# Copying the repeated value rows of batches 4 to 7 on VectorE at step 6 instead of on ScalarE at steps 7 and 8

### What does this kernel compute?

```python
STRIDES = [1, 1, 2, 2, 2, 2, 4, 4, 4, 4, 8, 8, 8, 8, 16, 16]
def hepos_attention(x, Wqkv, bqkv, Wout, bout):
    qkv = x @ Wqkv + bqkv
    q, k, v = jnp.split(qkv, 3, axis=-1)
    ...
    for h, stride in enumerate(STRIDES):
        k_s = k[:, h, ::stride, :]
        v_s = v[:, h, ::stride, :]
        scores = jnp.einsum('bqd,bkd->bqk', q[:, h], k_s) * scale
        attn = jax.nn.softmax(scores, axis=-1)
        outs.append(jnp.einsum('bqk,bkd->bqd', attn, v_s))
    ...
    return out @ Wout + bout

attn_out = hepos_attention(x, Wqkv, bqkv, Wout, bout)
h = layer_norm(x + attn_out, gamma, beta)
ffn = jax.nn.relu(h @ W1 + b1) @ W2 + b2
return layer_norm(h + ffn, gamma, beta)
```

### Which lines change?

The four copies into `xk` of batches 4 to 7 leave ScalarE, where two stood at the end of step 7 and two at the end of step 8, and are issued all four on VectorE at the end of its step 6, behind the normalisation of batch 1's output. They wait there for the copy of the turned rows (`copied`). What is copied, the semaphore and its count are the same.

```diff
     def scalar(act):
-        def repeated(h, of):
-            for reps, stride, keys, at in of:
-                act.activation(free(xk[:, HB * h, at:at + 1], [[XK, HB], [keys, reps], [1, keys]]),
-                               free(xnT_all[:, HT * h:HT * h + 1], [[P, HB], [0, reps], [stride, keys]]),
-                               ACT.Copy).then_inc(S[f"xk{h}_ready"], 1)
...
                 if n == QK_AT:
                     queries_and_keys_out(1)
-                if n in (QK_AT + 1, QK_AT + 2):
-                    repeated(1, REPEATED[2 * (n - QK_AT - 1):2 * (n - QK_AT - 1) + 2])
                 if n == OT0:
                     out_out(0)
...
     def vector(dve):
-        def repeated(of):
-            dve.wait_ge(*normed("copied", 1))
+        def repeated(h, of):
+            dve.wait_ge(*normed("copied", h + 1))
             for reps, stride, keys, at in of:
-                dve.tensor_copy(free(xk[:, 0, at:at + 1], [[XK, HB], [keys, reps], [1, keys]]),
-                                free(xnT_all[:, 0:1], [[P, HB], [0, reps], [stride, keys]])).then_inc(S["xk0_ready"], 1)
+                dve.tensor_copy(free(xk[:, HB * h, at:at + 1], [[XK, HB], [keys, reps], [1, keys]]),
+                                free(xnT_all[:, HT * h:HT * h + 1], [[P, HB], [0, reps], [stride, keys]])).then_inc(
+                    S[f"xk{h}_ready"], 1)
...
             if u >= REPEAT_AT:
-                repeated(REPEATED[2 * (u - REPEAT_AT):2 * (u - REPEAT_AT) + 2])
+                repeated(0, REPEATED[2 * (u - REPEAT_AT):2 * (u - REPEAT_AT) + 2])
...
                 if n >= 4 and n % 2 == 0:
                     normalised(n // 2 - 2)
+                if n == QK_AT:
+                    repeated(1, REPEATED)
                 if n == OT0 + 1:
                     with_y(0)
```

### Where does the old version spend its time?

One profiled execution on the slowest core, in us unless ns is written; L12 is line 12 of the kernel. 1 busy time (PEld: TensorE's weight loads), 2 busy tenths in 40 slices (PEclk: granted clock), 3 DMA queues, 4 the chain that ended last, 5 costly groups with the idle time before them and its releaser, 6 DMA issues. The chain is left out here.

```text
span 556.6 us, 9788 instructions
## 1 busy us (share of the span) xinstructions
PE 499.6 (90%) x3268; PEld 358.3 (64%) x3268; DVE 378.3 (68%) x897; ACT 329.9 (59%) x747; POOL 227.3 (41%) x249
## 2 busy tenths in 40 slices
PE   3879999899689998999989899878999987999995
PEld 1546676577436666888866686643667555777774
DVE  4388777878746746776878444663675278788875
ACT  2557776577447764556563534221767175998983
POOL 2768830000144653666766634330012462544320
PEclk9999999999989999999999969986999987999998
DMA  6733310000010001344310000011000001211101
GB/s 188 200 78 87 85 30 2 1 2 1 1 58 2 1 2 60 126 123 137 126 43 0 2 1 0 2 33 44 1 1 2 1 1 38 64 52 38 38 0 38
DMA packets 23458, 23.75 MB, mean 43 GB/s; under 512 B 3419, under 2 KB 17557, under 8 KB 23317
## 3 DMA queue, kind: packets, MB, share of 16 engines
q1 hardware_dynamic: 22560, 22.58, 13.9%
q10 hardware_dynamic: 852, 0.60, 0.4%
HBM read 22.56 MB, written 0.61 MB: 42 GB/s over the span
## 5 line engine op out<-in xcount | busy, mean ns | idle before, releaser
L2214 DVE TENSOR_TENSOR e_h_lo<-e_h,e_h_hi 128x512 fp32r<-128x512 f32 x60 | 50.8, 877 | 15.4 <-ACT e_h_hi L2075 15.4
L1219 POOL TENSOR_TENSOR c_late<-c_late 128x512 f32<-128x512 f32 x32 | 42.6, 1332 | 28.8 <-ACT c_late L1163 25.1
L2071 ACT ACTIVATE e_h<-e_h,m_b 128x512 f32<-128x512 f32 x64 | 43.6, 687 | 10.9 <-PE e_h L1972 10.9
L514 ACT ACTIVATE a_p<-a_s,a_m 128x128 f32<-128x128 f32 x128 | 49.4, 390 | 0.0
L2075 ACT ACTIVATE e_h_hi<-e_h 128x512 fp32r<-128x512 f32 x64 | 38.5, 632 | 0.0
L1169 ACT ACTIVATE e_h_hi<-c_late 128x512 fp32r<-128x512 f32 x34 | 21.5, 632 | 27.0 <-DVE c_late L1278 19.5
L2113 POOL TENSOR_TENSOR m_w_hi<-m_w,e_one 128x512 fp32r<-128x512 f32 x16 | 17.8, 1114 | 44.3 <-PE e_y L1972 28.2
L1284 DVE TENSOR_TENSOR e_h_lo<-c_late,e_h_hi 128x512 fp32r<-128x512 f32 x34 | 24.0, 707 | 16.4 <-ACT e_h_hi L1169 13.4
L919 POOL TENSOR_TENSOR rstd<-var,eps_pow 128x1 f32<-128x1 f32 x16 | 9.0, 561 | 62.2 <-DVE var L890 62.2
L577 DVE SCALAR_TENSOR_TENSOR a_s<-a_score,a_bias 128x512 f32<-128x512 f32 x32 | 22.1, 689 | 18.0 <-PE a_score L413 17.8
L647 POOL TENSOR_TENSOR rstd<-var,eps_pow 128x1 f32<-128x1 f32 x8 | 4.6, 576 | 72.2 <-DVE var L613 72.2
(11 more groups left out here) (364 smaller groups left out, 1469.4 us busy)
## 6 DMA issues: line engine op xcount, KB each, us to landing
c_late<-spread SPq DMA_DIRECT2D x32, 256.0 KB, 3.2
m_w<-in_L_ffn_W SPq DMA_DIRECT2D x16, 256.0 KB, 3.0
a_raw<-in_experts SPq DMA_DIRECT2D x17, 192.0 KB, 2.3
a_wkv<-in_L_attn_Wkv SPq DMA_DIRECT2D x2, 512.0 KB, 5.6
a_reversed<-scratch SPq DMA_DIRECT2D x4, 256.0 KB, 5.3
a_pick_f<-in_pick SPq DMA_DIRECT2D x1, 768.0 KB
x_all<-in_x SPq DMA_DIRECT2D x2, 256.0 KB, 4.7
a_wq<-in_L_attn_Wq SPq DMA_DIRECT2D x1, 512.0 KB, 5.9
```

The lines of the kernel that those rows point to most:

```text
L514: done = act.activation(p[g % 3][:, h, :], s[g % 3][:, h, :], ACT.Exp, bias=m[g % 3][:, h:h + 1], accum_out=r[g % 3][:, h:h + 1])
L1219: pool.tensor_tensor(gc[k % 2][:, :], g[u % 2][:, :], c[k % NC][:, :], ALU.mult).then_inc(S["weighted"], 1)
L2071: act.activation(h[half][f], hb[f][:, :], ACT.Gelu, bias=b1[j][:, f:f + 1]).then_inc(S["gelu_done"], 1)
L2214: dve.tensor_tensor(h_lo[half][f][:, :], h[half][f], h_hi[half][f][:, :].bitcast(F32), ALU.subtract).then_inc(S["lo_done"], 1)
```

### How fast was the old version?

| | |
|---|---|
| time, median of 3 executions | 552.94 us (551.53 to 556.58) |
| time of the profiled execution | 558.34 us |
| its span on the core | 556.6 us |
| TensorE matmul busy | 499.6 us (90%) |
| VectorE busy | 378.3 us (68%) |
| ScalarE busy | 329.9 us (59%) |
| GpSimd busy | 227.3 us (41%) |
| mean granted TensorE clock | 0.96 |

### What happened to the run time?

Run time went down by 1.0%.

The changed kernel took 550.13 us as the median of 20 executions (546.94 to 554.62); the kernel before, in 20 executions of its own beside and before them, took 557.84 us (551.28 to 565.03). The ratio is 0.9899, with a 95% interval of 0.9869 to 0.9928: about 1% faster. It leaves out executions more than 1.5% above the fastest of the same kernel, which are five of the 20 of before and none of after's; by the medians of all, the difference is 7.7 us (1.4%).

What follows compares the result with a forecast made beforehand. TensorE was taken to bound these steps; 2.15 us of idle time and about 3.5 us of half clock make 5.6 us, which off 552.9 gives 547.3 us, with a range of 544.5 to 551.5.

Steps and rivals of the forecast that it cites:

- The cause: Step 9, ahead of batch 4's values: TensorE idles 2.15 us for ScalarE's last copy into xk, then runs at half clock.
- The place: VectorE's step 6: four copies fit into 2.09 us of idle time and should hardly delay the maxima of step 7.
- The price: VectorE's step 6: the four moved copies take about 0.52 us each, 2.1 us in all.
- the half clock's term: TensorE behind the wait, steps 8 to 12: running at half clock costs about 3.5 us of the 5.6 us gain.
- the pace of full clock: Scores of steps 6 and 8 start 5.7 us apart, so steps 8 to 12 need 11.4 us instead of 17.0.
- nothing later absorbed the gain: After these steps: nothing seems to absorb the 5.6 us, since TensorE is as good as continuously busy to their end.
- The base: Whole kernel: the time before the change, 552.9 us, from which the 5.6 us gain was taken.
- The doubt about the clock: Timed executions: the clock may not fall in all of them; with the idle time alone gone, 550.8 us.
- The way to the other side: Step 7: copies much longer beside GpSimd's key blocks hold up the maxima, TensorE idles, clock falls earlier; about 555 us.

### Why the prediction came out as it did

**The cause was read rightly.** It was that TensorE stood still for 2.15 us ahead of the values of batch 4 because ScalarE's last copy ended only then, though the profile names no releaser, and that the half clock behind it was the larger part of the bill. That is what the runs show. The main cause of the measured outcome is the removal of that wait: from the scores of step 8 to the first up matmul the kernel took 29.78 us before and 21.09 after, 8.69 us less, of which 6.40 us are the clock and 2.29 the wait. Filling the wait with matmuls that nothing needs, with the copies left on ScalarE, brought 29.78 down to 23.38 us and kept the clock at 1.00; with the copies on VectorE but two steps later, the idle time (3.88 us) and the half clock came back and the stretch took 27.65 us; with ScalarE's load put back and nothing waiting for it, it took 21.07. The Trainium skill, in "TensorE: Matmul & The Clock Gate", section "What's actually happening", says that the throttled state is the default and that activity releases it. These traces agree in that the clock stood at 0.50 behind the idle time and at 1.00 where the same wait was filled, but the release was slow: in the kernel before TensorE's rows are busy for all of 13.15 us behind the idle time, and the clock stood at 0.50 for all of them.

**The place was read rightly.** The prediction let the four copies fit into VectorE's 2.09 us of idle time at step 6, at 2.1 us in all. They took 1.38 us and left 0.80 us idle ahead of the next maxima. The price was too high because it was the median of four earlier copies of three sizes, two of which ran beside GpSimd's work: the copy of 256 columns took 626 ns there and 378 ns at step 6. The error was on the safe side.

**The step that failed is the size of the half clock's term.** The sum put 3.5 us on the half clock, and it was 6.40 us; the idle time, put at 2.15 us, was 2.29. The prediction took the pace of full clock from steps 6 to 8, 5.7 us for a round of two steps, so that two rounds would need 11.4 us instead of 17.0: a gain of 5.6 us, 3.5 of it the clock. But the round from step 6 holds the matmuls of the second half's queries and keys, which no later round has; in the timeline after, two pairs of matmuls on the turned rows, they fill 311.10 to 312.90 us. The two rounds from step 8 to step 12 took 4.22 and 4.69 us (314.89, 319.11, 323.80), 8.91 in all, so 8.12 us were to be had there, and 0.57 behind step 12, where the half clock still ran. The pace should have been taken from a round with the same content. As was forecast, nothing later absorbed the gain in that pair of traces: the spans differ by 8.8 us, though it takes 2.00 us lost ahead of the stretch and 2.1 gained behind it, which only happen to cancel. Against the executions at large the gain is smaller than the 8.69 us of that pair of traces: in one of three more profiles of the kernel before, the stretch took 26.12 us, and the mean of the four, 28.87 us, gives 7.8 us.

**The base was low, which hid the miss.** The prediction took 5.6 us off 552.9, the median of three executions. Twenty executions gave 557.84. A gain that was 2 us too small, taken from a base that was 4.9 us too low, gave 547.3, and 550.13 was measured. The two errors pull opposite ways, so that the measured time lies near the forecast is partly luck. So does the ratio of 0.9899, which is the forecast 1.0% but leaves out the slowest executions of the kernel before: the medians of all executions differ by 7.7 us, 1.4%.

**The doubt about the clock was only partly right.** The prediction gave 550.8 us for the case that the clock doesn't fall in the timed executions. It fell behind this wait in all four traces of the kernel before. What differed is how long it stayed down, and whether it fell once more.

**The way to the other side exists, but not at that place.** It was that the copies might take much longer beside GpSimd's key blocks and hold up step 7. With the copies two steps later, beside a busy GpSimd, the four did take 3.14 us instead of 1.38. At step 6, however, GpSimd has nothing to do until 313.33 us, when the new keys are out, and the copies end at 313.48.

### What carries over to other kernels?

A wait of 2 us on TensorE can cost four times its length when the clock falls behind it (8.69 us here): read the granted clock of the stretch after the wait before the wait is priced, and fill it with matmuls, as one run did here (23.38 us for the stage instead of 29.78), to tell the two parts apart. Copies that TensorE waits for should go to whichever engine can end them early; the engine matters less than the step, but look at what its neighbours do in that step. The pace by which a saving is sized has to come from a round of the same content, and the base from more than three executions when they spread by 1%.

### What did the runs show of the hardware that was not expected?

The same copies on VectorE took twice as long beside GpSimd's work. Groups by line and shape (busy us, mean ns) of the changed kernel, copies at step 6, GpSimd idle for nearly all of them:

```profile
L1837 DVE COPY a_xk<-xnT_all 128x512 f32<-128x512 f32 x2 | 0.9, 517 | 0.0
L1837 DVE COPY a_xk<-xnT_all 128x256 f32<-128x256 f32 x1 | 0.4, 378 | 0.0
```

And of the kernel with the copies two steps later, beside GpSimd's key blocks:

```profile
L1837 DVE COPY a_xk<-xnT_all 128x512 f32<-128x512 f32 x2 | 2.0, 1049 | 0.0
L1837 DVE COPY a_xk<-xnT_all 128x256 f32<-128x256 f32 x1 | 0.8, 815 | 0.0
```

The copy of 512 columns went from 517 to 1049 ns, and that of 256 from 378 to 815. The trace of the kernel before had a sign of it already, in VectorE's copies of batches 0 to 3: the copy of 256 columns, beside GpSimd's key blocks, took longer than those of 512, which ran without them.

```profile
L1845 DVE COPY a_xk<-xnT_all 128x512 f32<-128x512 f32 x2 | 1.0, 522 | 0.0
L1845 DVE COPY a_xk<-xnT_all 128x256 f32<-128x256 f32 x1 | 0.6, 626 | 0.0
```

GpSimd paid as well: a group of ten key blocks took 4.81 us beside the copies and 4.08 to 4.12 in the other traces. The Trainium skill, in "SBUF — State Buffer", section "SBUF: two separate sides", describes a pair of ports that GpSimd and some of VectorE's operations share as an exclusive lock, so that one of them blocks. The trace agrees that both lose time, but doesn't show the lock itself.

The half clock is not in proportion to the wait: behind 2.14 to 2.15 us of idle time it ran for about 13 us and cost 8.69 us with the wait in three of four traces of the kernel before, in the fourth it ended after about 4 us behind 2.16 us and came back later, and behind 3.88 us, with the late copies, it ended after about 5.4 us. What ends it, no run here shows.
